# Issue order of attention scores, values and side work around the softmax exponentials

### What is the reference?

```python
x = hidden_states                                   # (2, 8192, 1024), 16 heads of 64
q, k, v = x @ Wq + bq, x @ Wk + bk, x @ Wv + bv     # per head, rotary embedding on q and k
scores = einsum('bhqd,bhkd->bhqk', q, k) / sqrt(64)
ctx = einsum('bhqk,bhkd->bhqd', softmax(scores), v)
x = layernorm(x + ctx)
x = layernorm(x + ffn(x))       # token-shifted: sigmoid gate times (relu(k)^2 @ Wv), three 1024 x 1024 products
```

### What does the change do?

The tensor program now goes by exponential instead of by unit. All scores of one exponential (two or three units) are issued back to back; then side work, if there is some, now only behind the scores of groups of three (the unit whose number is 4 modulo 5, instead of 1); then all values due in this group, the first of them starting on the row half that the last score doesn't use. The first values of a segment are held back to the second group after the one that carries the previous segment's last values, and all that are due by then are issued there together. The context transposes of a segment are made one segment later than before, in the first side slot behind the group with the last values of the segment after it. VectorE's program follows the same order.

```diff
-LATE = 5
-def side_work(hp, cfg, slots):
+def side_work(hp, cfg, slots, gaps):
...
-    sums = [m for m in range(2 * cfg.NQT) if hp > 0 or m > 0]
+    sums = [(gaps[m], m) for m in range(2 * cfg.NQT) if hp > 0 or m > 1]
+    if hp == cfg.HP - 1:
+        sums.append((gaps[-1] + 4, 2 * cfg.NQT))
...
-        if sums and slots[t] >= 2 * cfg.KT * 2 * sums[0] + LAG + LATE + 1:
-            use = ("T", sums.pop(0), 1)
+        if sums and t >= sums[0][0]:
+            use = ("T", sums.pop(0)[1], 1)
...
-    SLOTS = [[... if u % 5 == 1]
+    SLOTS = [[... if u % 5 == 4]
...
+    def last_values(seg):
+        u = seg * KC + KC - 1 + LAG
+        return GROUP_OF[u] if u < NU else len(GROUPS)
+    def gaps(hp):
+        return [0 if hp == 0 and m == 0 else
+                min(t for t, u in enumerate(SLOTS[hp])
+                    if GROUP_OF[hp * UPH + u] > last_values(hp * 2 * NQT + m - 1))
+                for m in range(2 * NQT)]
...
-    def value_steps(seg):
-        return [seg * KC + w + LAG + (max(0, LATE - w // 3) if seg > 0 else 0) for w in range(KC)]
-    VALUES = {}
-    for seg in range(NSEG):
-        for w, step in enumerate(value_steps(seg)):
-            VALUES.setdefault(step, []).append(seg * KC + w)
+    VALUES = [[] for _ in range(len(GROUPS) + 1)]
+    for v in range(NU):
+        seg = v // KC
+        g = GROUP_OF[v + LAG] if v + LAG < NU else len(GROUPS)
+        VALUES[max(g, last_values(seg - 1) + 2) if seg > 0 else g].append(v)
...
-                        r = ctx_transposes(hp * 2 * NQT + i - 1)
+                        r = ctx_transposes(hp * 2 * NQT + i - 2)
...
-                for half in ((1, 0), (0, 1))[u % 2]:
+                for half in (1 - last, last):
...
-            for u in range(NU + LAG):
-                if u < NU:
-                    scores(u)
-                if slot_at(u) is not None and slot_at(u)[1] in PLAN[u // UPH]:
+            for g, (u, k) in enumerate(GROUPS):
+                for m in range(u, u + k):
+                    scores(m)
+                if slot_of(g) is not None and slot_of(g)[1] in PLAN[u // UPH]:
...
-                for v in VALUES.get(u, []):
-                    values(v)
+                for v in VALUES[g]:
+                    values(v, (u + k - 1) % 2)
```

More of the change, by code:

```diff
@@ L601, in build_program, with slot_of @@
     GROUP_OF = [g for g, (u, k) in enumerate(GROUPS) for _ in range(k)]
-    SLOTS = [[u - hp * UPH for u in range(hp * UPH, (hp + 1) * UPH) if u % 5 == 1]
+    SLOTS = [[u - hp * UPH for u in range(hp * UPH, (hp + 1) * UPH) if u % 5 == 4]
              for hp in range(HP)]
-    PLAN = [side_work(hp, cfg, SLOTS[hp]) for hp in range(HP)]
-    def slot_at(u):
+    def last_values(seg):
[6 more added lines that the diff above has]
+                for m in range(2 * NQT)]
+    PLAN = [side_work(hp, cfg, SLOTS[hp], gaps(hp)) for hp in range(HP)]
+    def slot_of(g):
+        u = GROUPS[g][0] + GROUPS[g][1] - 1
         hp = u // UPH
-        if hp < HP and u - hp * UPH in SLOTS[hp]:
+        if u - hp * UPH in SLOTS[hp]:
             return hp, SLOTS[hp].index(u - hp * UPH)
         return None
-    def value_steps(seg):
-        return [seg * KC + w + LAG + (max(0, LATE - w // 3) if seg > 0 else 0) for w in range(KC)]
-    VALUES = {}
-    for seg in range(NSEG):
-        for w, step in enumerate(value_steps(seg)):
-            VALUES.setdefault(step, []).append(seg * KC + w)
+    VALUES = [[] for _ in range(len(GROUPS) + 1)]
[3 more added lines that the diff above has]
+        VALUES[max(g, last_values(seg - 1) + 2) if seg > 0 else g].append(v)
     def v_at(c):
@@ L799, in _ @@
                     elif kind == "T":
-                        seg = hp * 2 * NQT + i - 1
+                        seg = hp * 2 * NQT + i - 2
                         if seg % 2 == 1:
@@ L824, in scores, with values @@
                           start=True, stop=True).then_inc(b_qk, 1)
-            def values(u):
+            def values(u, last):
                 hp, seg, w = u // UPH, u // KC, u % KC
@@ L929, in _ @@
             pe.wait_ge(a_wv1, 16)
-            for u in range(NU + LAG):
-                if u < NU:
-                    scores(u)
-                if slot_at(u) is not None and slot_at(u)[1] in PLAN[u // UPH]:
-                    hp, t = slot_at(u)
+            for g, (u, k) in enumerate(GROUPS):
+                for m in range(u, u + k):
+                    scores(m)
+                if slot_of(g) is not None and slot_of(g)[1] in PLAN[u // UPH]:
+                    hp, t = slot_of(g)
                     kind, i, part, parts = PLAN[hp][t]
@@ L952, in _ @@
                         juse += 1
-                for v in VALUES.get(u, []):
-                    values(v)
+                for v in VALUES[g]:
+                    values(v, (u + k - 1) % 2)
+            for v in VALUES[len(GROUPS)]:
+                values(v, (NU - 1) % 2)
             take_j()
@@ L1061, in read_bank @@
                 elif kind == "T":
-                    normalize(hp * 2 * NQT + i - 1)
+                    normalize(hp * 2 * NQT + i - 2)
             def products(hp, kind, i):
@@ L1090, in _ @@
             juse = 0
-            for u in range(NU + LAG):
-                if slot_at(u) is not None:
-                    hp, t = slot_at(u)
+            seg = 0
+            for g in range(len(GROUPS)):
+                if slot_of(g) is not None:
+                    hp, t = slot_of(g)
                     kind, i = last_part(hp, t - 2)
@@ L1108, in _ @@
                             read_bank(hp, kind, i)
-                if u > KC and u % KC == LAG - 1:
-                    sum_ctx(u // KC - 1)
+                if g == last_values(seg):
+                    sum_ctx(seg)
+                    seg += 1
+            sum_ctx(NSEG - 1)
             dve.wait_ge(b_jfull, juse + 1)
```

### What does the profiler show before the change?

The page is one execution under the profiler, slowest core; times in us unless marked ns, Lnnn a source line. Parts: engine busy times, 40 slices in busy tenths (PEclk is TensorE's granted clock), DMA queues, the critical chain, the costliest instruction groups (busy, mean ns, idle before and its releaser), DMA issues. The chain is left out here.

```text
span 2936.9 us, 53158 instructions; the slowest of 8 cores (2918.0 to 2936.9 us)
## 1 busy us (share of the span) xinstructions
PE 2504.4 (85%) x17032; PEld 1241.1 (42%) x17032; DVE 990.2 (34%) x2279; ACT 2290.9 (78%) x1964; POOL 408.3 (14%) x405
## 2 busy tenths in 40 slices
PE   5888888899999999999989888988898778763887
PEld 2334433444444444444444444444444434332333
DVE  3543323233434333333333323332333100004563
ACT  3447777888888888888888888888888888874443
POOL 1110111000110011000100100011001000005563
PEclk9989999999999999999999999999999999986999
DMA  7965466222232232122323232232232100004211
GB/s 190 277 182 121 128 157 157 84 69 98 101 100 71 98 101 69 70 83 101 111 96 109 98 69 82 103 115 58 87 108 84 33 5 5 5 6 142 86 58 58
DMA packets 79211, 277.19 MB, mean 94 GB/s; under 512 B 24564, under 2 KB 26868, under 8 KB 57718
## 3 DMA queue, kind: packets, MB, share of 16 engines
q1 hardware_dynamic: 48246, 223.26, 21.9%
q0 software_dynamic: 30720, 50.54, 9.2%
HBM read 256.80 MB, written 46.34 MB: 103 GB/s over the span
## 5 line engine op out<-in xcount | busy, mean ns | idle before, releaser
L967 ACT ACTIVATE pt_sb<-ps_s,mhat_sb 128x1024 bf16<-128x1024 f32 (+1 forms) x1643 | 2081.2, 1322 | 340.3 <-PE ps_s L821 338.0
L821 PE MATMUL ps_s<-qd,kd 64*128 64x512 bf16 x4096 | 1381.0, 379 | 242.9 <-ACT pt_sb L967 238.0
L838 PE MATMUL ps_y<-pt_sb,v_sb 64*65 64x512 bf16 x4096 | 1335.4, 387 | 1.0 <-ACT pt_sb L967 0.9
L838 PE MATMUL ps_x<-pt_sb,v_sb 64*65 64x512 bf16 x4096 | 1335.7, 388 | 0.0
L821 PEld LDWEIGHTS ps_s<-qd,kd 64*128 64x128 bf16 x4096 | 384.3, 94 | 585.7 <-issue 497.5
L838 PEld LDWEIGHTS ps_y<-pt_sb,v_sb 64*65 64x65 bf16 x4096 | 428.9, 106 | 206.0 <-issue 101.7
L838 PEld LDWEIGHTS ps_x<-pt_sb,v_sb 64*65 64x65 bf16 x4096 | 429.3, 106 | 190.5 <-issue 97.5
L775 POOL TENSOR_TENSOR ksq<-kpre 128x512 bf16<-128x512 bf16 x112 | 116.4, 1042 | 1424.5 <-DVEq L1012 740.9
L1010 DVE TENSOR_SCALAR kpre<-ps_j,bk_sb 128x512 bf16<-128x512 f32 x112 | 84.0, 750 | 588.5 <-PE ps_j L863 588.4
L863 PE MATMUL ps_j<-xb,wk_sb 128*128 128x512 bf16 x896 | 235.6, 386 | 39.2 <-DMA xb<-x_t 31.7
L986 DVE COPY ctxT<-ps_x 65x512 f32<-65x512 f32 x64 | 44.0, 687 | 437.2 <-PE ps_x L838 372.8
(11 more groups left out here) (143 smaller groups left out, 1604.0 us busy)
## 6 DMA issues: line engine op xcount, KB each, us to landing
xb<-xT_spill SPq DMA_DIRECT2D x96, 1024.0 KB, 5.5
xf<-x_t SPq DMA_DIRECT2D x32, 1024.0 KB, 11.1
cs_sb<-cs SPq DMA_DIRECT2D x128, 256.0 KB, 2.9
xb<-x_t POOLq DMA_DIRECT2D x16, 1024.0 KB, 11.4
xT_spill<-xb SPq DMA_DIRECT2D x16, 1024.0 KB, 7.3
v_sb<-v_spill SPq DMA_DIRECT2D x6, 2080.0 KB, 8.9
v_spill<-vsb POOLq DMA_DIRECT2D x16, 520.0 KB, 5.3
ctx_spill<-ctxn POOLq DMA_DIRECT2D x32, 256.0 KB, 2.8
```

What stands on the lines that cost most here:

```text
L821: pe.matmul(ps_s[:, bank * 512:(bank + 1) * 512], kd[hp % 2][h][row:row + 64, (w // 2) * 128:(w // 2 + 1) * 128], qd[hp % 2][h][row:row + ...
L838: r = pe.matmul((ps_x, ps_y)[half][0:65, :], v4[half * 64:half * 64 + 64, hp % 2, v_at(c), h * 65:h * 65 + 65], pt_sb[half * 64:half * 64 ...
L967: act.activation(pt_sb[:, (u % 15) * 512:(u % 15 + k) * 512], ps_s[:, (u % 5) * 512:(u % 5 + k) * 512], AF.Exp, bias=mhat_sb[:, hp:hp + 1] ...
```

### What were the times without the change?

| | us |
|---|---|
| median of 3 runs (lowest to highest) | 2939.84 (2937.34 to 3122.68) |
| profiled execution, its own time / its span | 2938.72 / 2936.9 |
| TensorE matmul busy | 2504.4 (85%) |
| ScalarE busy | 2290.9 (78%) |
| VectorE busy | 990.2 (34%) |
| GpSimd busy | 408.3 (14%) |
| scores matmuls (L821), 4096: busy / idle of TensorE before them | 1381.0 / 242.9, of it 238.0 until an exponential |
| values matmuls (L838), 8192: busy | 2671.1 |
| projections of k (L863), 896 matmuls, one: | 0.386 |

### What was expected?

The prediction took ScalarE, waiting for scores between exponentials, as the middle stage's nearest limit. Savings of 25, 40 and 33 us sum to 98, against 13 us for the burst: 2940 - 98 + 13 = 2855 us, range 2790 to 2915.

### Did it help?

Change in run time: -4.7%.

| | before | after |
|---|---|---|
| median of the runs, us | 2939.05 (2937.34 to 3122.68, 4 runs) | 2802.35 (2798.81 to 2862.55, 4 runs) |
| ratio after / before, 95% interval | | 0.9533 (0.9511 to 0.9554) |
| profiled execution, own time / span, us | 2938.72 / 2936.9 | 2800.65 / 2798.8 |

A forecast was written before the change was run, and what follows sets the result against it.

The forecast's parts named there:

- The main cause: Middle stage, scores of three: back to back, third score 0.3 us behind the first, 0.35 less, over 0.26 us ScalarE idle.
- A pair without side work costs 2.65 us: Last head pair: 0.24 us saved on each of 102 pairs of exponentials, 25 us.
- Head pairs 4 to 6 save 40 us: Some 45% of slots, with half a projection, stay near 2.85 us; mean falls to about 2.74 over 307 pairs.
- Head pairs 0 to 3 are nearly full on TensorE and save 33 us: Only TensorE's remaining waits can go: an estimated 0.08 us a pair over 410 pairs.
- The burst of held-back values: Some seven units issued at once at each of 64 segments, a cost of 0.2 us each, 13 us.
- The forecast's way to a slower kernel: Next scores pass the 1.54 us exponential: 1.5 us a segment, 0.1 us a full slot, 2975 us; slower 0.10.

### Why was the prediction right?

The forecast was 2855 us within 2790 to 2915, faster by over 2%; measured were 2802.35 us, 0.9533 of before. Direction and mechanism held, and the sum was too small: 98 us of gain less 13 of cost, against 140.0 us measured in the middle stage.

**The main cause.** A pair of exponentials takes the scores of three units, then those of two. The scores of three could start only when the exponential of three had freed its banks, and the exponential of two covered them for about 1 us. With values between, the third score started 0.65 us behind the first, and ScalarE stood idle about 0.3 us before most exponentials of three. With the scores back to back all three take 0.62 us and are done in time. Back to back alone, with side work, transposes and held-back values as before, the kernel took 0.9525 of before, like the whole change. With values between the scores of three again, and all else as changed, it took 2947.56 us, and the two scores of the other exponential, left back to back, saved nothing.

The Trainium skill, TensorE: Matmul & The Clock Gate, under The mechanism, says that matmuls on different row groups run at the same time and start and end in program order. The trace agrees: the two values matmuls of a unit, on the two row halves, start together where TensorE is full and 0.09 us apart in most of the last head pair, while one takes 0.38 us, and units follow each other at 0.21 to 0.22 us. By that order values issued between two scores put the second one off.

**A pair without side work costs 2.65 us, which saves 25 us in the last head pair: mis-sized.** Over the whole last head pair a pair took 2.53 us (260.2 us over 103), and the 84 pairs with nothing but scores and values took 2.46 on the mean, against 2.83 before. The head pair saved 39.2 us. Of these, 31.1 are waits of ScalarE, which fell from 38.7 to 7.6 us; 7.1 of the 31.1 are long waits at short falls of TensorE's clock, told of below, 11.2 us before and 4.1 after, which the forecast left out. The other 8 us are overlap of neighbouring exponentials (an estimated 10 us, less 2 by which the exponentials themselves got longer). For a pair the forecast took 2.54 us for the two exponentials and added something. But 2.54 contains one overlap of neighbours, since a wait follows; when no exponential waits there are two overlaps a pair, each about 0.1 us (1.549 + 1.122 = 2.67 us for one of each, and 8 exponentials in a row took 9.89 us, 2.47 a pair). The same shows on the page: the exponentials' busy time fell by 23 us though one takes 1325 ns as before. The Trainium skill, ScalarE: Activation LUTs, under What ACT_TABLE_LOAD costs, says that back-to-back activations overlap by about 93 ns. The trace agrees within 10 ns: where two of the exponentials overlap, they do so by 103 ns on the median, before and after.

**Head pairs 4 to 6 save 40 us: mis-sized in part for the same reason.** They saved 57.1 us. The forecast put 45% of the pairs at 2.85 us, as they carry half a projection, and the others at 2.65. The others took 2.60 on the mean (114 with nothing besides at 2.47, 69 with other side work at 2.81): some 10 us of the 17. The rest is that only 121 of 304 pairs, 40%, carry half a projection, and that before the change a pair took 2.89 us on the mean and not 2.87.

**Head pairs 0 to 3 are nearly full on TensorE and save 33 us: right in kind.** They saved 43.7 us. A pair with half a projection went only from 2.87 to 2.81 us on the median (2.89 to 2.83 on the mean), in which TensorE has no gap. 72 such pairs give 5 of the 10 us a head pair; the rest comes from the some thirty pairs without one. A quarter fewer matmuls in the projections cut each such pair by another 0.20 us in head pairs 1 to 3, which shows that TensorE's work sets them.

**The burst of held-back values costs 0.2 us a segment, 13 us: not found as a cost.** Going back to the old hold-back and transposes made the middle stage 14 us longer with side work behind groups of three (16 on the median of eight cores). With side work behind groups of two it made it 8 us shorter on the profiled cores, but only 2 us on the median ones (2269.7 against 2271.7 us), which is no difference that these runs can tell. What these parts are worth depends on each other, and they are small. What was not separated is hold-back from transposes.

**The forecast's way to a slower kernel: the burst, or side work plus three units' values, keeps TensorE from the next scores.** Of the second the wait exists: 27.4 us before 100 exponentials of two, where before there was next to none. But it only replaces the 35.2 us that the other exponential waited. With side work behind groups of two it moved back there, 25.0 us before 100 exponentials of three.

So the mis-sized term is the price of a pair without a wait, 2.65 us: 2.46 where nothing else stands, 2.53 over the last head pair. The gain of 140.0 us is 55 over the forecast's net 85: 14 in the last head pair and some 10 in head pairs 4 to 6 are mainly this price, 7 more in head pairs 4 to 6 are the two shares just named, 11 stand in head pairs 0 to 3, and 13 are the cost of the burst that did not show. All these errors had one sign, and the measured time lies only 12 us inside the lower end of the range.

### What carries over to other kernels?

Where two engines hand over buffers in turn, look at which handover ends last: here the wider group's scores had to be done inside the shorter exponential, and their spacing alone decided over the gain. Work that nobody waits for goes behind the work that an engine waits for, not between its pieces. Once the waiting engine runs without a pause, price it by a stretch of the trace in which it already does, not by the sum of a pair that still contains a wait. Where the other engine is full, moving its work about only moved the wait, and less work shortened the time.

### What did the runs show of the hardware?

TensorE's clock fell for a few microseconds at a time, and mostly where TensorE has slack: in the kernel before 3 to 6 times on each core in the last head pair, and 0 to 2 times in head pairs 1 to 3, which are three times as long. With the change it was 1 to 3 times in the last head pair. Windows of all engines around one segment's start in the last head pair of the kernel after (columns: stretch, length, busy of PE, PEld, DVE, ACT, POOL, then the granted clock):

```profile
2260.00:2268.00 8.00, 5.52 (x39) 3.13 (x40) 1.37 (x2) 8.00 (x8) 0.00 (x0) 1.00 0.00 0
2268.00:2272.00 4.00, 4.00 (x25) 1.80 (x25) 0.61 (x2) 2.07 (x2) 0.77 (x1) 0.62 0.05 15
2272.00:2280.00 8.00, 6.58 (x52) 3.50 (x48) 0.00 (x0) 7.69 (x7) 0.00 (x0) 0.98 0.09 27
```

Before it TensorE had been busy for 5.52 of 8 us, its values held back; then the clock was 0.62 over 4 us, most of it at the lower of its two levels (1.2 GHz), just as the burst of held-back values ran. The timeline inside and behind that stretch:

```profile
2269.42 0.63 PE L854 MATMUL ps_x<-pt_sb,v_sb 64*65 64x512 bf16 x1
...
2269.84 0.63 PE L854 MATMUL ps_x<-pt_sb,v_sb 64*65 64x512 bf16 x1
...
2272.31 1.11 ACT L986 ACTIVATE pt_sb<-ps_s,mhat_sb 128x1024 bf16<-128x1024 f32 x1 [2.24 <-PE ps_s L837]
```

Units follow at 0.42 instead of 0.21 us, and ScalarE waits 2.24 us once. This and one like it (1.87 us) make half of the last head pair's 7.6 us of waits. The kernel before had seven waits of over 1 us in its last head pair, 11.2 us in sum, each right behind or in such a fall (clock 0.58 to 0.75 in the 5 us before it); the first of them, from its windows and its timeline:

```profile
2336.00:2341.00 5.00, 5.00 (x29) 2.25 (x29) 0.61 (x2) 3.15 (x3) 0.76 (x1) 0.66 0.01 3
```

```profile
2341.26 2.54 ACT L967 ACTIVATE pt_sb<-ps_s,mhat_sb 128x1536 bf16<-128x1536 f32 x2 [2.10 <-PE ps_s L821]
```

With back to back alone, which holds values back in the old way, the clock fell too, but no wait reached 1 us on the profiled core. One of the falls there, in and behind which the exponentials waited 0.19, 0.59 and 0.67 us:

```profile
2292.00:2295.00 3.00, 3.00 (x15) 1.75 (x14) 0.00 (x0) 2.22 (x3) 0.00 (x0) 0.50 0.03 5
```

With a quarter of the projections' matmuls left out there were four long waits (1.80 to 2.25 us, 8.2 in sum), and the last head pair, with no projection in it, took 262.9 us on that core instead of 260.2. Counts differ from core to core: waits of over 1 us in the last head pair are 3 to 7 before, 1 to 3 after, 0 to 2 with back to back alone and 0 to 4 with fewer matmuls. What decides how many there are, and whether the burst makes a fall dearer, stays open; no run separated it.
